# Two transformer layers on one core: preparation inside the first layer's block, maxima split over two turns, last window turn in pairs

## The edit

The function `setup` is gone. Its loads, constants and transposes stand in the block of `layer0`: the first sequence and the qkv weights are loaded first, the weights of layer 1 are transposed in turn -1 (step "later_weights"), and the weights of the experts and of the light and heavy attention are loaded in turn 0 by SP ("later_loads"). The maxima of groups 0 and 1 of a sequence stay a turn ahead of its scores; those of groups 2 and 3 move into the turn of the scores. In `layer1` the last turn has its own order, in which two windows overlap and use different PSUM banks, and picks are spread over four turns and not three.

```diff
-L0_AT = {"v": 1, ..., "max": (4, 47.5), "parts": 0.3, "minus_max": 2.92, ...
+L0_AT = {"later_weights": 24, "v": 1, ..., "max": (2.5, 46), "parts": 0.3, "minus_max": 2.92, ...
          "lay_out": (26, 40.8), "project": (11.01, 18.9), "split": (1.54, 5), "weigh": 2.01, "scores": (-0.2, 40.5), ...
+def ahead(name, idx):
+    if name == "max":
+        return 1 if idx[0] < N_MAX // 2 else 0
+    if name in ("parts", "minus_max"):
+        return 1 if idx[0] < GROUPS // 2 else 0
+    return AHEAD[name]
 def l0_plan(p2, p1, front, i=None):
+    if p1 and not p2:
+        put(L0_AT["later_weights"], "later_weights")
+    if i == 0:
+        put(0, "later_loads")
+    first, end = L0_AT["max"]
+    step = (end - first) / N_MAX
+    for half, wanted in ((1, p2), (0, p1)):
+        for k in range(N_MAX // 2) if wanted else ():
+            put(first + (k + (1 - half) * N_MAX // 2) * step, "max", half * N_MAX // 2 + k)
+        for j in range(GROUPS // 2) if wanted else ():
+            last = first + ((j + 1 + (1 - half) * GROUPS // 2) * len(MAX_UNITS) - 1) * step
+            put(last + L0_AT["parts"], "parts", half * GROUPS // 2 + j)
+            put(last + L0_AT["minus_max"], "minus_max", half * GROUPS // 2 + j)
...
         @block.sync
+            sp.dma_start(g.xs[:, 0:T, :], x[:, 0:T, :]).then_inc(x0_loaded, 16)
+            sp.dma_start(nat[:, 0:3, :], w["L0_attn_w_qkv"]...).then_inc(wqkv_loaded, 16)
...
+                sp.wait_ge((rows_clear, later_rows_clear)[a], 2)
...
                     elif name == "minus_max":
                         sp.wait_ge(mT_made, upto(b, GROUPS, n + 1))
-                        sp.dma_start(qS[1 - a][ROW_MAX:ROW_MAX + 3, 4 * n:4 * n + 4, :], mT[:]).then_inc(mlaid, 16)
+                        sp.dma_start(qS[b % 2][ROW_MAX:ROW_MAX + 3, 4 * n:4 * n + 4, :], mT[:]).then_inc(mlaid, 16)
...
         @block.vector
+            dve.memset(qS[0][:].bitcast(F32), 0.0).then_inc(rows_clear, 1)
...
+                    elif name == "later_weights":
+                        dve.wait_ge(w_loaded, 48)
+                        dve.tensor_copy(rep[:], ...).then_inc(rep_made, 1)
+                        dve.wait_ge(w_turned, 1)
+                        (seven copies out of PSUM, four of blk4, eleven for mbeta)
...
-TURN_SLOTS = 11
-PICKED = {B - 3: 10, B - 2: 12, B - 1: PICKS - 22}
+TURN_SLOTS = 13
+PICKED = {B - 4: 9, B - 3: 9, B - 2: 10, B - 1: PICKS - 28}
...
+def last_l1_plan():
+    order = ["scores 0", "scores 1", "pick", "turned_scores 0", "weigh 0", "turned_scores 1", "scores 2", "turn_out 0", "project_out 0",
+             "pick", "weigh 1", "turned_scores 2", "scores 3", "turn_out 1", "project_out 1", "pick", "pick", "place 0", "weigh 2",
+             "turned_scores 3", "turn_out 2", "project_out 2", "place 1", "weigh 3", "turn_out 3", "project_out 3"]
...
+        def score_banks(i, n):
+            return 4 if i == B - 1 and n % 2 else 0
```

More of the change, by code:

```diff
@@ L89 @@
 PRODUCTS = ((3, 2, -1.5, 1), (5, 2, -1.0, 3), (7, 4, -1.0, 3), (9, 6, -1.0, 3), (10, 4, -1.0, 6))
[L92 to L206, removed]
-                for k, dst in ((0, g.wkh), (1, g.wvh)):
-                    dve.tensor_copy(dst[:, c * 256:c * 256 + 256].rearrange("p (h d) -> p h d", h=4),
-                                    heads[:, :, k, :]).then_inc(moved, 1)
-            dve.wait_ge(made, 9)
-            dve.wait_ge(beta_ld, 16)
-            for first in range(0, P, 32):
-                quad = slice(first, first + 32)
-                dve.tensor_copy(blk4[quad, :], g.blk[quad, quad]).then_inc(mb, 1)
-            dve.wait_ge(mb, 4)
-            for k in range(11):
-                dve.tensor_scalar(g.mbeta[:, k, :], blk4[:], betac[:, k:k + 1], BETA_FACTOR[k], ALU.mult, ALU.mult).then_inc(mb, 1)
-            dve.wait_ge(mb, 15)
-            dve.wait_ge(moved, 7)
@@ L262, in quad_of @@
     return grp * QUADS + next(q for q, end in enumerate(QUAD_ENDS) if u <= end)
-L0_AT = {"v": 1, "hidden": 3, "logits": 4.8, "max": (4, 47.5), "parts": 0.3, "minus_max": 2.92, "norm": (0.5, 2.5, 3.5, 4.6), "turn": 8.9,
+L0_AT = {"later_weights": 24, "v": 1, "hidden": 3, "logits": 4.8, "max": (2.5, 46), "parts": 0.3, "minus_max": 2.92, "norm": (0.5, 2.5, 3.5, 4.6), "turn": 8.9,
          "lay_out": (26, 40.8), "project": (11.01, 18.9), "split": (1.54, 5), "weigh": 2.01, "scores": (-0.2, 40.5), "turn_out": 3.3,
          "out_turn": 46.1, "out_project": 48}
+AHEAD = {"later_weights": 0, "later_loads": 0, "v": 1, "hidden": 1, "logits": 1, "norm": 2, "turn": 2, "project": 2, "split": 2, "lay_out": 2,
+         "scores": 0, "weigh": 0, "turn_out": 0, "out_turn": 0, "out_project": 0}
+def ahead(name, idx):
[4 more added lines that the diff above has]
+    return AHEAD[name]
 def l0_plan(p2, p1, front, i=None):
@@ L281, in put @@
         at.setdefault(u, []).append(step)
+    if p1 and not p2:
+        put(L0_AT["later_weights"], "later_weights")
+    if i == 0:
+        put(0, "later_loads")
     if p1:
         put(L0_AT["v"], "v"), put(L0_AT["hidden"], "hidden"), put(L0_AT["logits"], "logits")
-        first, end = L0_AT["max"]
-        step = (end - first) / N_MAX
-        for k in range(N_MAX):
-            put(first + k * step, "max", k)
-        for grp in range(GROUPS):
-            last = first + ((grp + 1) * len(MAX_UNITS) - 1) * step
-            put(last + L0_AT["parts"], "parts", grp)
-            put(last + L0_AT["minus_max"], "minus_max", grp)
+    first, end = L0_AT["max"]
[7 more added lines that the diff above has]
+            put(last + L0_AT["minus_max"], "minus_max", half * GROUPS // 2 + j)
     if front:
@@ L360, in layer0 @@
                    "out_turn": (oT_made, 1), "out_project": (x_made, 1)}
-        AHEAD = {"v": 1, "hidden": 1, "logits": 1, "max": 1, "parts": 1, "minus_max": 1, "norm": 2, "turn": 2, "project": 2, "split": 2, "lay_out": 2,
-                 "scores": 0, "weigh": 0, "turn_out": 0, "out_turn": 0, "out_project": 0}
-        g.spent_sems = range(g.spent_sems.start, max(m.sems) + 1)
+        betac = m.sb("betac", [P, 11])
+        blk4 = m.sb("blk4", [P, 32])
+        nat = PT[:, 0:4, :].rearrange("p a (c d) -> p (a c) d", d=P)
+        rep = PT[:, 4, :].rearrange("p (r a d) -> p r a d", r=4, a=4)
+        (x0_loaded, x1_loaded, wqkv_loaded, first_loaded, w_loaded, beta_ld, ident_made, ident_b, made, rows_clear, later_rows_clear, padded,
+         wqkv_turned, wqkv_made, rep_made, w_turned, moved, mb) = (m.sem(n) for n in (
+             "x0_loaded x1_loaded wqkv_loaded first_loaded w_loaded beta_ld ident_made ident_b made rows_clear later_rows_clear padded "
+             "wqkv_turned wqkv_made rep_made w_turned moved mb").split())
+        FIRST_LOADS = 7
+        g.spent_sems = range(min(m.sems), max(m.sems) + 1)
         block = ctx.enter_context(nc.Block())
@@ L368, in _ @@
         def _(sp):
+            x = w["L0_attn_x"].rearrange("b (t p) d -> p (b t) d", p=P)
+            sp.dma_start(g.xs[:, 0:T, :], x[:, 0:T, :]).then_inc(x0_loaded, 16)
+            sp.dma_start(nat[:, 0:3, :], w["L0_attn_w_qkv"].rearrange("(c p) d -> p c d", p=P)).then_inc(wqkv_loaded, 16)
             for sem in loop_sems:
                 sp.sem_inc(sem, PRIME)
+            with nc.allow_non_contiguous_dma(reason="columns of small vectors"):
+                for dst, src in (
+                    (g.bqkv[:], w["L0_attn_b_qkv"].rearrange("(c p) -> p c", p=P)),
+                    (g.bv[:], w["L0_attn_b_qkv"][2 * P:3 * P].rearrange("(a d) -> a d", a=1).to_broadcast([P, P])),
+                    (g.bo[:], w["L0_attn_b_out"].rearrange("(a d) -> a d", a=1).to_broadcast([P, P])),
+                    (g.ws1[:, 0:64], w["L0_ffn_Ws1"]), (g.ws2[0:64, :], w["L0_ffn_Ws2"]), (g.wr[:], w["L0_ffn_Wr"]),
+                    (nat[:, 3, :], w["L0_attn_w_out"]),
+                ):
+                    sp.dma_start(dst, src).then_inc(first_loaded, 16)
+                sp.dma_start(g.xs[:, T:2 * T, :], x[:, T:2 * T, :]).then_inc(x1_loaded, 16)
+                sp.dma_start(betac[:], w["L1_attn_beta"].rearrange("h (a m) -> h a m", a=1)
+                             .to_broadcast([H0, HD0, 11])).then_inc(beta_ld, 16)
+            sp.dma_start(nat[:, 4:7, :], w["L1_attn_w_in"].rearrange("(c p) d -> p c d", p=P)).then_inc(w_loaded, 16)
+            sp.dma_start(nat[:, 7, :], w["L1_attn_w_out"]).then_inc(w_loaded, 16)
+            sp.dma_start(nat[:, 8:16, :], w["L1_ffn_wkv_heavy"].rearrange("(c p) d -> p c d", p=P)).then_inc(w_loaded, 16)
+            sp.dma_start(g.xs[:, 2 * T:B * T, :], x[:, 2 * T:B * T, :]).then_inc(g.x_loaded, 16)
             sp.wait_ge(rows_set, 4)
             for a in range(2):
+                sp.wait_ge((rows_clear, later_rows_clear)[a], 2)
                 for rows, r, kind in [(kS[a], ROW_POS, 0), (qS[a], ROW_POS, 1)] + [(kS[a], ROW_MAX + c, 2) for c in range(3)]:
@@ L378, in turn @@
                 for name, *idx in plan:
-                    b = i + AHEAD[name]
+                    b = i + ahead(name, idx)
```

(176 more changed lines are left out.)

## The program it belongs to

```python
xn = layernorm(x)                       # layer 0
s = q @ k.T / sqrt(8) + alibi_causal    # 16 heads of 8 features
x = x + softmax(s) @ v @ w_out.T + b_out + moe(xn)
xn = layernorm(x)                       # layer 1
light = window_attention(rmsnorm(xn))   # windows of 128 tokens, 8 heads of 64
routed: 50 steps of coordinate descent per token score, top 256 keys and top 128 queries,
        heavy attention over the chosen tokens, added back in their places
x = x + chebyshev_attention(xn) + light + heavy
```

## The kernel as it stood

| what | value |
|---|---|
| time, median of 3 | 1177.24 us (1174.54 to 1178.64) |
| profiled execution, its own time | 1173.03 us |
| its span | 1171.3 us |
| TensorE busy | 990.5 us (85%) |
| VectorE busy | 765.8 us (65%) |
| ScalarE busy | 468.7 us (40%) |
| one maximum on VectorE (line 655), x352 | 635 ns mean |
| one exp of layer 0 on ScalarE (line 589), x320 | 594 ns mean |

### Profiler output for the unedited kernel

One profiled execution on the slowest core, in us unless ns is written; L12 is line 12 of the kernel. 1 busy time (PEld: TensorE's weight loads), 2 busy tenths in 40 slices (PEclk: granted clock), 3 DMA queues, 4 the chain that ended last, 5 costly groups with the idle time before them and its releaser, 6 DMA issues. The chain is left out here.

```text
span 1171.3 us, 20841 instructions
## 1 busy us (share of the span) xinstructions
PE 990.5 (85%) x7827; PEld 667.9 (57%) x7882; DVE 765.8 (65%) x2109; ACT 468.7 (40%) x829; POOL 45.4 (4%) x59
## 2 busy tenths in 40 slices
PE   1478898989898899748989898998988876899997
PEld 1234455555555555313766666675756665788886
DVE  5396777877787765286656574756698755455643
ACT  0115565757565466525524242442424211223231
POOL 5100010100101000010000000000000000000000
PEclk8588999999999999969999999999999955899996
DMA  7322313022222300000000000000000000000000
GB/s 188 79 61 35 65 34 72 29 58 51 36 60 41 62 11 3 1 2 3 1 1 1 1 1 1 1 1 1 3 1 1 1 1 1 1 19 10 19 10 18
DMA packets 34916, 28.85 MB, mean 25 GB/s; under 512 B 5248, under 2 KB 33632, under 8 KB 34816
## 3 DMA queue, kind: packets, MB, share of 16 engines
q1 hardware_dynamic: 30400, 23.84, 9.4%
q10 hardware_dynamic: 4416, 3.67, 1.2%
HBM read 18.10 MB, written 8.45 MB: 23 GB/s over the span
## 5 line engine op out<-in xcount | busy, mean ns | idle before, releaser
L655 DVE TENSOR_REDUCE l_mx<-ps 128x1 f32<-128x512 f32 (+3 forms) x352 | 210.3, 635 | 71.1 <-PE ps L496 69.4
L589 ACT ACTIVATE l_PT<-ps 128x512 f32<-128x512 f32 x320 | 180.4, 594 | 74.0 <-PE ps L516 72.9
L492 PE MATMUL ps<-l_kS,l_qS 128*128 128x256 bf16 (+3 forms) x489 | 120.4, 307 | 11.6 <-issue 8.4
L512 PE MATMUL ps<-l_qS,l_kS 128*128 128x128 bf16 (+3 forms) x480 | 109.1, 296 | 0.5 <-ACT l_PT L589 0.3
L530 PE MATMUL ps<-l_PT,l_va 128*32 128x512 f32 (+3 forms) x1024 | 89.1, 444 | 6.9 <-ACT l_PT L589 6.9
L496 PE MATMUL ps<-maskb,identb 128*128 128x128 bf16 (+2 forms) x352 | 87.8, 250 | 1.6 <-issue 0.5
L492 PEld LDWEIGHTS ps<-l_kS,l_qS 128*128 128x128 bf16 x512 | 46.0, 99 | 75.4 <-DVE l_mx L655 35.7
L516 PE MATMUL ps<-maskb,identb 128*128 128x256 bf16 (+1 forms) x320 | 80.9, 253 | 2.2 <-issue 0.7
L1172 PEld LDWEIGHTS ps<-l_lv,l_PT 128*128 128x128 f32 x512 | 66.7, 207 | 21.6 <-issue 13.9
L1172 PE MATMUL ps<-l_lv,l_PT 128*128 128x65 f32 x512 | 67.9, 290 | 6.5 <-ACT l_PT L1279 3.3
L512 PEld LDWEIGHTS ps<-l_qS,l_kS 128*128 128x128 bf16 x512 | 45.2, 99 | 38.1 <-ACT l_PT L589 9.0
(11 more groups left out here) (288 smaller groups left out, 1871.9 us busy)
## 6 DMA issues: line engine op xcount, KB each, us to landing
by_feature<-l_part SPq DMA_DIRECT2D x16, 384.0 KB, 2.5
l_qS<-by_feature SPq DMA_DIRECT2D x96, 64.0 KB
l_kS<-by_feature SPq DMA_DIRECT2D x96, 64.0 KB
out_dram<-xs SPq DMA_DIRECT2D x8, 256.0 KB, 2.3
w<-in_L_ffn_W_dram ACTq DMA_DIRECT2D x2, 256.0 KB, 11.4
nat<-in_L_ffn_wkv_heavy_dram SPq DMA_DIRECT2D x1, 512.0 KB, 10.2
xs<-in_L_attn_x_dram SPq DMA_DIRECT2D x1, 512.0 KB, 12.6
wkvl<-in_L_ffn_wkv_light_dram ACTq DMA_DIRECT2D x1, 512.0 KB, 7.7
```

What stands on the lines that cost most here:

```text
L492: pe.matmul(ps[:, bank, x * N:(x + 1) * N], lhsT=q[:, h, qt * P:(qt + 1) * P], rhs=k[:, h, 0:N], start=x == 0, stop=False)
L512: pe.matmul(ps[:, bank, c:c + N], lhsT=kS[a][:, h, kt * P:(kt + 1) * P], rhs=qS[a][:, h, kt * P:S], start=c == 0, stop=False)
L589: act.activation(PT[:, n % PT_SLOTS, :], ps[:, BANK_S + n % SLOTS, :], ACT.Exp).then_inc(exped, 1)
L655: dve.tensor_reduce(mx[:, grp % 2, qt, heads[0]:heads[-1] + 1], ps[:, BANKS_MAX[(b * N_MAX + n) % 3], 0:len(heads) * (qt + 1) * P].rearran ...
```

## Measured

Change in run time: +4.9%.

The changed kernel takes 1230.78 us (median of 4, 1227.92 to 1239.38), the kernel before 1175.89 us in the runs beside it: a ratio of 1.0487, 95% interval 1.0415 to 1.056. It is 55 us slower. The span of the profiled execution goes from 1171.3 to 1226.2 us.

The account below looks back on a forecast made before the run. TensorE paces the first layer's steady turns; chains of short steps bound the start and the second layer's last turn. 1177 - 34 + 54 is 1197, taken as 1189 us for some stall given back; range 1148 to 1205.

Parts of the forecast that it names:

- 34 us of gains: Start, fill turn and last turn of layer 1 win 18, 5 and 18 us; last turn of layer 0 loses 7.
- the term for the stall: Layer 0: group 3's scores wait for the maxima's store behind the lay_out, about 9 us in six turns, 54 us lost.
- give-back: Layer 0: some of the stall returns in the slack at the ends of turns, so 1189 us and not 1197.
- Start and fill together: Kernel start and fill turn: second layernorm earlier, 18 us won; fewer maxima against later weights, 5 us won.
- the second layernorm: Kernel start: it moves from 42.59 us to about 24 us, 18 us won.
- the fill: Fill turn: loses 22 of 44 maxima, 14 us, but takes in the later weights, about 9 us: 5 us won.
- The later weights: Fill turn: taking them in costs about 9 us of VectorE.
- The last turn of layer 0: It gains the 22 maxima moved from the fill turn, about 7 us of TensorE: 7 us lost.
- The last turn of layer 1: Two windows in flight, not four in series, leave some 42 of 60 us: 18 us won.
- The way to the other side: Layer 0: group 3's store lands before its scores or costs 2 us a turn; about 1150 us, faster 0.38.

## Looking back

### Why the prediction was wrong

The forecast was 1189 us, from 34 us of gains and a new stall of 54 us, part of it taken as given back; 1230.78 us were measured. The direction and the main mechanism were right. Two steps failed: the term for the stall was too small, and 8 us were taken off for a give-back that did not come. Of the 42 us that the forecast was too low, the longer waits are 16 us (70.3 and not 54) and the give-back 8; another 19 us are what the turns lost beyond the waits, because the sixth sequence's output came 89.3 us later than with the store put ahead of the gather that held it up (475.03 against 385.75). The three are 43 us; the gains came 0.6 us larger than said, and the kernel before took 1 us less than the forecast started from.

**The main cause.** The maxima of the last group of heads moved into the turn of their scores. Their store stands at position 26.18 in SP's list, just behind a 13-DMA gather at position 26. SP works in order, so the store, ready at 170.33 us in one turn, was issued at 177.00 and in use only at 185.28, while TensorE needed it at about 173. With the gather moved to 26.5, behind the store, and nothing else changed (the right order, below), the kernel took 1142.22 us and not 1230.78: this order costs 88.6 us, and without it the change is a gain of 2.5% (ratio 0.9751, interval 0.9675 to 0.9827).

**The stall, said to be 9 us a turn in six turns.** Six turns is right; 11.7 us each was measured (70.3 us in six waits). The 9 us took the landing from a case of the kernel before, where ScalarE saw such a store landed 5.4 us after it was issued; in the six turns here it took 6.3 to 8.4 us. The rest of the 9 us was right: in the turn just named TensorE needed the store 3.7 us before it was issued. A landing as long was in the kernel before as well: in its fill turn a store issued at 82.26 us, behind the same gather, held ScalarE's next copy until 90.74, 8.5 us. The range should have been built on both.

**"Some of the stall should be given back in the slack at the ends of turns."** This step failed outright. A turn grew by 14.7 us against the same kernel with the right order (67.2 and 52.5), 3 us more than the wait itself. After the wait TensorE ran 3 us at the 1.2 GHz level (granted clock 0.50), having run at 1.00 before it, and a score matmul of 512 columns took 0.61 us where it takes 0.38. In the same turn the growth was 14.1 us with a wait of 11.9, and 1.7 of the 2.1 us more lay behind the wait: from the loading of the first scores' weights to the addition of the sequence's output it took 20.7 us, and 18.9 in the kernel with the right order. What share of this is the clock was not measured apart. VectorE and ScalarE stood during the wait as well, so no work was done in advance that could have saved time later.

**The gains, said to be 34 us.** They came: with the stall taken away the profiled execution's span is 1136.7 us, 34.6 us under the 1171.3 before. The parts were off in both directions, so that the total fits is in part luck. Start and fill together were said to bring 23 us and brought 25.5 (first sequence's output at 148.94 before, 123.42 with the right order). Within that, the second layernorm was said to come 18 us earlier and came 11.6 us earlier, because a normalizing operation of VectorE took 6.73 us under GpSimd's memsets (with those memsets moved to VectorE it came another 4.0 us earlier); the fill then brought about 14 us and not 5. The later weights took VectorE 6.3 us there and not 9 (49.19 to 55.47); what brought the rest was not traced. The last turn of layer 0 was said to lose 7 us and lost 3.6 (35.1 to 38.7). The last turn of layer 1 was said to win 18 us and won 14.7 (15.7 with the right order): the prediction left out that two picks and the first part of the placing stand in VectorE's list ahead of window 2's division, for which TensorE stood 4.73 us. The other turns of both layers lost some 3 us together.

**The way to the other side,** a store that lands in time and a total near 1150 us, was described rightly and is what the kernel does as soon as the order is right (1142.22 us).

### What to carry to other kernels

When a step is moved closer to the one that needs it, look at its place in every in-order list it passes through, the DMA queue's above all: a small store that comes 0.18 positions behind a large gather waits for the gather's own inputs, for its issue and for its data. Price such a stall by its longest instance in the trace, and add what the restart costs, the lower clock included; here, where the engine that sets the pace stood and the others with it, nothing came back. A gain and a loss in one change should be tried apart: the same change is 4.9% slower or 2.5% faster by one number in a list.

### What the runs showed of the hardware

A short operation of VectorE can be held for microseconds by a memset on GpSimd. A normalizing TENSOR_SCALAR of 128x128 that takes 0.34 us took 6.73 us while two memsets of 3.5 us ran one behind the other on GpSimd, and it did not end between the two; with those memsets moved to VectorE, four such operations took 1.11 us. Tiny operations differed by kind. A TENSOR_SCALAR of 128x4, which takes 0.17 us at the second layernorm, took 2.13 us at 6.49 us, beside GpSimd's memsets of 3.77 to 9.94 us; in the kernel before, TENSOR_TENSOR and SCALAR_TENSOR_TENSOR operations of 128x4 took 0.16 us each beside memsets of 26.84 to 29.56 us. The Trainium skill describes such blocking in "SBUF — State Buffer", section "Who interferes with whom": operations such as tensor_scalar can run in a mode that takes a port pair shared with GpSimd, and the one that comes second is blocked until the other has finished. The trace agrees, with the 6.73 us.

A store of 12 KB issued behind a gather of 13 transfers, twelve of them of 64 KB, on the same queue was in use 6.3 to 8.4 us after its issue in the six turns of the changed kernel; issued ahead of the gather, it was in use 2.8 us after. The Trainium skill says in "DMA: Bandwidth & Descriptors", section "Queues, rings and completion order", that each engine takes a ring's descriptors in order. Landings of 8.3 us behind the gather agree with that.

How late the store came followed the rate at which the same gather moved, which differed from turn to turn. Two such stretches of the changed kernel (the last figure is GB/s):

```profile
174.90:181.90 7.00, 0.00 (x0) 0.00 (x0) 0.00 (x0) 0.00 (x0) 0.00 (x0) 0.72 0.57 78
310.40:316.40 6.00, 0.00 (x0) 0.00 (x0) 0.00 (x0) 0.00 (x0) 0.00 (x0) 0.56 0.57 92
```

One of the kernel before:

```profile
184.60:189.60 5.00, 4.95 (x48) 2.94 (x42) 3.33 (x11) 3.17 (x7) 0.00 (x0) 1.00 0.56 105
```

The stores behind these three were in use after 8.3, 6.6 and 5.4 us. The four turns of the changed kernel with gathers at 77 or 78 GB/s had 8.3 to 8.4 us, the two at 92 had 6.3 and 6.6. A busy TensorE does not decide the rate: it was 105 GB/s with TensorE busy for 4.95 of 5 us, and 76 GB/s in the fill turn of the kernel before with TensorE busy for 5.07 of 7 us, as well as 77 to 92 with all engines at rest. What sets it was not found.
